# Rebuilding one of nine bilinear weights inside a matmul, and a last convolution cut into 32 by 32 tiles

## The diff under test

Only eight of the nine products are stored and loaded back, in 16 partitions to a group instead of 18. The other two partitions of each group hold 1.0, set once by GpSimd, and the place matrix puts them at the ninth neighbour, with -1 there from each of the other eight: the nine weights sum to 1. GpSimd still makes nine products. Within a partition of the rows the order is now tap, then pair of lines (it was pair, then tap); the offset loads (L503) name their partitions in that order.

The last convolution now multiplies on sixteen tiles of 32 by 32 (image by quad of the unit's lines) with 112 columns each, where it had four tiles of 64 by 64 with 224 columns each; its sums lie in four PSUM banks instead of two, and so it waits for all copies of the turned windows. The loads of x1 and the stores of the output are cut to fit: four transfers each a unit, of 928 and 896 byte runs, instead of two.

```diff
-        w_dram = scratch("w_scratch", (HALVES * DU, IB, JJ, OBACK * PART))
+        w_dram = scratch("w_scratch", (HALVES * DU, IB, SENT, OBACK * PART))
-        rows = instead(P, 2, NPAIR, TAPS * PART)
+        rows = instead(P, 2, TAPS, NPAIR * PART)
...
-                            ap=[[LY * OROW, NPAIR], [OBLK, TAPS], [1, OBLK]])).then_inc(offsets_in[a], 16)
+                            ap=[[OBLK, TAPS], [LY * OROW, NPAIR], [1, OBLK]])).then_inc(offsets_in[a], 16)
...
                                      weight[:, b, :, :, h * PART:(h + 1) * PART].rearrange(
-                                         "p y x n -> p (y x) n")).then_inc(weight_stored[b], 16)
+                                         "p y x n -> p (y x) n")[:, 0:SENT, :]).then_inc(weight_stored[b], 16)
...
-                        sp.dma_start(rows[first:first + JJ * 2, :, :, :].rearrange("p b q n -> p b (q n)"),
+                        sp.dma_start(rows[first:first + SENT * 2, :, :, :].rearrange("p b t n -> p b (t n)"),
...
-                for h in range(2):
-                    sp.dma_start(x1_back[h * 2 * C:(h + 1) * 2 * C, a, :].rearrange("p (q n) -> p q n", q=IP),
+                for j in range(QUADS):
+                    sp.dma_start(x1_back[j * C:(j + 1) * C, a, :].rearrange("p (b n) -> p b n", b=IB),
...
+                    sp.wait_ge(ones_set, 1)
                     load_rows(0)
...
+            nc.gpsimd.memset(rows.rearrange("p b t n -> p (b t n)"), 1.0).then_inc(ones_set, 1)
...
-                    for half in range(2):
-                        for q in range(IP):
-                            r, c = slice(q * 2 * C, (q + 1) * 2 * C), slice(half * 2 * C, (half + 1) * 2 * C)
-                            mm = pe.matmul(ps[c, 6 + q, 0:acc_n], w3[r, k, :],
-                                           some(sampled[r, :], k * LINE + (half * HALF + ky) * PART + kx,
-                                                (PART, HALF), (1, HALF_W)), start=(k == 0), stop=(k == TAPS - 1))
+                    for j in range(QUADS):
+                        for b in range(IB):
+                            r, c = slice(b * C, (b + 1) * C), slice(j * C, (j + 1) * C)
+                            mm = pe.matmul(ps[c, 4 + b, 0:acc_n], w3[r, k, b % 2 * C:(b % 2 + 1) * C],
+                                           some(sampled[r, :], k * LINE + (j * LY + ky) * PART + kx,
+                                                (PART, LY), (1, HALF_W)), start=(k == 0), stop=(k == TAPS - 1))
...
                     if j == 0 and not first:
-                        pe.wait_ge(turned_act, 2 * t + 1)
+                        pe.wait_ge(turned_act, 2 * (t + 1))
+                        pe.wait_ge(turned_dve, t + 1)
...
+        if jy * NJ + jx < SENT:
+            place[:, ly, (jy * NJ + jx) * 2 + quad, lx, quad, ly + NJ - 1, lx + NJ - 1] = -1
```

## What the kernel has to compute

```python
x = x + _L0_conv_ref(_gn(x), w_bin, w1x1, b1x1, gamma, beta)
x = x + _L1_conv_ref(_gn(x), w_off, b_off, w, b)

def _L1_conv_ref(x, w_off, b_off, w, b):
    offset = conv2d(x, w_off, b_off, STRIDE, PAD)      # dy, dx of each of 9 taps and pixel
    return deform_conv2d(x, offset, w, b)

# in deform_conv2d, for each of the 9 taps k = (ki, kj)
py = base_y[None, :, None] + ki * DIL + off[:, k, 0]
px = base_x[None, None, :] + kj * DIL + off[:, k, 1]
samples.append(bilinear_sample(x_t, py, px))
...
out = jnp.einsum('kbhwc,ock->bohw', sampled, weight.reshape(O, C, K * K))
```

## Baseline

| what | before |
|---|---|
| time, median of 3 (lowest to highest) | 1603.31 us (1602.0 to 1604.51) |
| the profiled execution: its time, and its span | 1612.89 us, 1611.1 us |
| TensorE (PE) busy | 1298.0 us, 81% |
| VectorE / ScalarE / GpSimd busy | 925.7 / 580.9 / 680.6 us |
| chain that ended last | PE 46%, DMA 25%, SyncE's queue 17% |
| ScalarE idle ahead of L815, ended by the landing of o_back | 32.3 + 29.1 us |
| idle of PE ahead of L1330 (offset and first convolutions), ended by GpSimd's mixing (L680) | 114.3 us |
| granted PE clock in 700 to 1500 us; in 1026.6 to 1029.1 us | 0.95; 0.50 |
| DMA share and rate in 700 to 1500 us | 0.69, 143 GB/s |

### One profiled run, no edit

How to read it: one execution, slowest core, us unless ns; L and a number is a source line. 1 busy time by engine, 2 the same in 40 slices (tenths; PEclk the granted TensorE clock), 3 DMA queues, 4 the chain that set the end, 5 groups by cost and what they waited for, 6 DMA issues and landing times.

```text
span 1611.1 us, 71586 instructions
## 1 busy us (share of the span) xinstructions
PE 1298.0 (81%) x30612; PEld 796.9 (49%) x30613; DVE 925.7 (57%) x1215; ACT 580.9 (36%) x755; POOL 680.6 (42%) x510
## 2 busy tenths in 40 slices
PE   0899999409995997688888888988988888889932
PEld 0455455203331332356666666666666666656711
DVE  4556654576763542456656665666656656666752
ACT  1000000131110220355555555555555555554411
POOL 3545454107643756043454454454354354444000
PEclk9999999759997999689989999999999989999965
DMA  9900000174556228556767666767667767668300
GB/s 251 340 0 0 0 0 0 58 267 132 156 168 228 61 65 247 104 104 145 144 139 149 142 136 142 143 140 150 138 135 152 141 134 153 140 137 159 89 12 7
DMA packets 227595, 201.73 MB, mean 125 GB/s; under 512 B 182804, under 2 KB 202350, under 8 KB 227314
## 3 DMA queue, kind: packets, MB, share of 16 engines
q1 hardware_dynamic: 226450, 186.93, 50.2%
q10 hardware_dynamic: 528, 13.70, 2.0%
q0 software_dynamic: 592, 0.83, 0.2%
HBM read 101.90 MB, written 99.52 MB: 125 GB/s over the span
## 4 chain that ended last, share of the span: by engine, by line
PE 46%; DMA 25%; SPq 17%; issue 6%; DVE 4%; ACT 1%; POOL 1%; ACTq 1%; DVEq 0%; POOLq 0%
PE ps L1330 29%; DMA images<-w_scratch 9%; DMA w_scratch<-images 8%; SPq L513 7%; PE ps L1392 6%; PE ps L1370 6%; SPq L503 4%; SPq L523 4%; PE ps L1382 2%; DMA o_back<-l_scratch 2%; DMA early<-in_x 2%; DMA l_scratch<-mixing 1%; DMA images<-in_x 1%; DMA g_scratch<-images 1%; PE ps L1355 1%
## 5 line engine op out<-in xcount | busy, mean ns | idle before, releaser
L1330 PE MATMUL ps<-mixing,kernels 128*128 128x448 f32 (+1 forms) x1344 | 519.5, 550 | 120.3 <-POOL mixing L680 114.3
L1330 PEld LDWEIGHTS ps<-mixing,kernels 128*128 128x128 f32 (+1 forms) x1344 | 227.2, 170 | 411.4 <-issue 283.4
L680 POOL TENSOR_TENSOR mixing<-images 128x560 f32 (+1 forms) x224 | 273.8, 1253 | 300.3 <-PE ps L1330 130.1
L1382 PE MATMUL ps<-images,early 32*32 32x108 f32 x18560 | 281.1, 273 | 17.5 <-issue 7.0
L703 POOL COPY windows<-strips 128x640 f32<-128x640 f32 x116 | 81.4, 733 | 492.9 <-PE ps L1355 492.9
L1382 PEld LDWEIGHTS ps<-images,early 32*32 32x32 f32 x18560 | 241.2, 106 | 71.2 <-issue 59.8
L1164 DVE COPY images<-ps 128x720 f32<-128x720 f32 x177 | 160.7, 908 | 194.9 <-PE ps L1370 193.9
L1392 PE MATMUL ps<-images,w 64*64 64x224 f32 x4176 | 257.6, 379 | 0.0
L1370 PE MATMUL ps<-images,place_sb 18*64 18x180 f32 x5664 | 161.9, 337 | 99.2 <-ACT images L837 55.6
L1159 DVE COPY images<-ps 128x648 f32<-128x648 f32 x174 | 157.9, 908 | 109.2 <-PE ps L1382 103.1
L782 ACT ACTIVATE early<-ps,chan 128x448 f32<-128x448 f32 (+1 forms) x56 | 35.3, 631 | 474.7 <-PE ps L1330 455.9
(11 more groups left out here) (103 smaller groups left out, 724.2 us busy)
## 6 DMA issues: line engine op xcount, KB each, us to landing
w_scratch<-images SPq DMA_DIRECT2D x232, 151.9 KB
images<-w_scratch SPq DMA_DIRECT2D x232, 151.9 KB
strips<-g_scratch SPq DMA_DIRECT2D x29, 581.0 KB, 7.0
kernels<-x_scratch SPq DMA_DIRECT2D x58, 232.0 KB, 6.4
x_scratch<-images SPq DMA_DIRECT2D x28, 464.0 KB, 2.8
images<-in_x SPq DMA_DIRECT2D x8, 1568.0 KB, 15.1
early<-in_x SPq DMA_DIRECT2D x28, 448.0 KB, 3.8
out<-mixing SPq DMA_DIRECT2D x55, 224.0 KB, 3.8
```

The costliest lines, as they stand in the source:

```text
L680: nc.gpsimd.tensor_tensor(mixed[:, a, i, :].rearrange("p (r x) -> p r x", r=LINES), lines(images, g, n, one), lines(images, g, n, other), ...
L1330: mm = pe.matmul(conv_ps[a][0:m, i, :], kernel, mixed[:, a, i, ky * W // 2:ky * W // 2 + HALFC], start=(ky == 0), stop=(ky == 2))
L1382: mm = pe.matmul(dst, turned[q, w, c], hats[q, at:at + SLOTS], start=True, stop=True)
```

## Timing with the edit

Faster: a run takes 4.3% less time than it did.

The kernel after took 1533.44 us (median of 4, 1529.18 to 1537.53) beside 1602.65 us for the kernel before on the same chip: a ratio of 0.9566, 95% interval 0.9533 to 0.9599. The profiled execution has a span of 1527.4 us.

The account below looks back on a forecast made before the run. TensorE was taken as busy for most of each step, waiting for late hats (55.6 us in 800) and rows (35.5 us). Terms -20 - 15 - 10 + 20 + 2, about -23 us, gave 1580 us, range 1548 to 1622 us.

Parts of the forecast that it names:

- 15 us for the offsets: ScalarE's waits for offsets to land, which make TensorE wait for hats: some 15 us expected to go.
- 20 us for the rows: TensorE's waits for rows of weights, 35.5 us in 800: some 20 us expected to go.
- a cost of 10 us for the tiles: Small convolution tiles: 10 us saved at half clock against about 20 us of longer instruction waits on TensorE.
- the offsets queue behind those loads, so they too land earlier: Offset loads: expected earlier behind row loads cut from 5.55 us to between 4 and 5 us.
- longer waits for instructions: TensorE, given 216 more matmul instructions a step, was to wait about 20 us longer for instructions.
- The loads of rows: Loads cut from 36 runs to 32, dividing evenly over 16 DMA engines: 5.55 us to between 4 and 5 us.
- The stores: Stores cut from nine products to eight: 6.36 us on the chain to shrink by a ninth, 0.7 us.
- a gain of 10 us at half clock: Convolution thirds at half clock: 0.8 us saved in each of perhaps a dozen, 10 us.
- the third was sized right: Convolution third at full clock: to keep its length, 1.37 us before, as 96 similar sampling instructions need 1.38 us.
- the forecast 1.7: Convolution third at half clock: 96 small tiles to take about 1.7 us at 17 ns apiece, beside 2.52 us.
- The memset: Memset on GpSimd: to add about 2 us where GpSimd holds the offset convolution.

## Review

### Why the prediction was wrong

The forecast was 1580 us, 1548 to 1622, for a kernel that took 1533.4 us beside 1602.7 before. The direction was right and the size far off, and every larger part was mis-sized. Added one after the other, and taken by the ratios to the kernel before, the reordered offset loads brought 63 us, the eight products 48 us, and the small tiles cost 41 us, which is 70 us in all. The forecast had 15 us for the offsets, 20 us for the rows and a cost of 10 us for the tiles.

**The main cause: how the offset loads are cut.** In the kernel before, each load of 18 rows of 3.7 KB from DRAM names its source as 2 by 9 rows; in the kernel after as 9 by 2. With that order alone, put into the kernel before, the time fell from 1598.8 to 1536.5 us. With the old order kept and each load issued as two loads of nine rows, it fell to 1535.1 us. The waits say how: ScalarE's wait for the offsets' landing fell from 61 us to 0.1 us or less with the order and to 6 us with the split loads, and with it went TensorE's wait for the hats (the placed weights) that ScalarE copies behind it, 55.6 us in 800. The 62 us are not these 55.6 us alone. With the new order a mean step lost 0.99 us in the stretch with the wait for hats, 0.20 us in the last third of the convolution behind it and 0.32 us in sampling, and gained 0.39 us in the stretch with the wait for rows, 1.16 us less in all. In the old form four such loads, 65 KB each, were 6.4 to 6.9 us in landing where they lay on the chain; from their last issue they took 7.3 to 7.6 us (medians) in the kernel before, 3.3 us with the new order and 4.0 to 4.2 us split. The Trainium skill, "DMA: Bandwidth & Descriptors", section "Why a DMA increments its semaphore by 16 and not by 1", has the rule: a transfer runs on the largest number of engines, 16 at most, that divides the slowest size of both its patterns. By it the old form ran on 2 engines, the new one and the split one on 9. The traces agree: a load updates its semaphore 3 times in the old form and 10 times in both others, in each case one more than the rule's number of engines.

**The step that failed** was "the offsets queue behind those loads, so they too land earlier", with 15 us for ScalarE's wait. The offsets were late by their own form and not by the queue ahead of them: with that form alone changed and the stores and loads of rows as before, all of the 55.6 us went. The diff showed the reordered sizes, and the prediction passed over them as a mere order of partitions.

**Sampling was to slow down, and sped up.** The forecast had some 20 us of longer waits for instructions. A mean step's sampling took 5.02 us before, 4.37 us after. With the new order of the offset loads alone it already takes 4.70, with the split loads 4.70 too, and at full clock it fell from 5.12 to 4.70 us: in the kernel with large tiles and nine products, the slow offset loads also held up TensorE's sampling. With small tiles and eight products they did not: with the old order put back into the kernel after, sampling at full clock took 4.34 us beside 4.31. So the other 0.3 us came with the small tiles (4.64 us with large ones in their place), and they are no gain: a bubble of 0.4 us came ahead of sampling (0.42 us in the mean at full clock, 0.07 with large tiles). Why the slow loads tell on sampling in one kernel and not in the other, whether through the fetching of instructions or otherwise, no run here shows.

**The rows.** The forecast took 20 us off the wait for rows; it went from 35.5 to 30.4 us. That is not because eight products are worth little, and this term too was mis-sized. With nine of them put back into the kernel after, the wait was 60.7 us and the time 1586.6 us, 53 us more; with large tiles and the new order, eight took 1489.3 us where nine took 1536.5. The wait for offsets had been hiding the wait for rows: with the order alone the latter rose to 59.8 us, and the eight products brought it back. Two waits in one step don't add up; each is covered by the other, and the value of shortening one was read from its own row only. The loads of rows shortened to about 5 us, as forecast: a load of 18 partitions updates its semaphore 10 times and one of 16 partitions 16 times, and by the rule above they run on 9 and on 16 engines. The stores, 5.3 to 7.4 us where 5.8 and 6.4 us stood before, did not shorten, and update their semaphores 13 times with nine products and with eight. What eight products bring while the offset loads are slow was not run.

**The small tiles.** The forecast had a gain of 10 us at half clock against those 20 us of instruction waits, so a cost of 10 us. At full clock the third was sized right: 1.41 us beside 1.37. At half clock (1.2 GHz, a granted clock of 0.5) it takes 2.02 us, not the forecast 1.7, beside 2.52; but there is little half clock left to gain on, the mean granted clock in 700 to 1400 us being 0.98 of 2.4 GHz after and 0.94 before. In the whole kernel the small tiles cost 44 us: with large tiles put back the kernel took 1489.3 us. With nine products it is much the same: 1586.6 us with small tiles and 1536.5 us with large ones. The small tiles' x1 loads and output stores in four pieces are not the reason, as the large tiles with four such pieces took 1488.1 us. Undisturbed steps show 12.55 us against 12.17, mostly (0.31 us) ahead of the first third, where TensorE waits for all turned windows; times 58 this makes 22 us, and 9 us more stand in the wait for rows. The mean steps are 13.58 us and 12.94 us, 36 us over 57 steps, so the other 5 us of them are in disturbed steps; a part of it may be the granted clock, which in 700 to 1400 us is 0.98 with small tiles and 0.99 with large ones. The rest of the 44 us is the uncertainty between occasions: the two spans are 39 us apart, and by the ratios to the kernel before it is 41 us.

**The memset**, forecast at 2 us, shows no cost. The first turned windows come at 652.9, 653.8 and 655.2 us in the three kernels with quick offset loads and no memset, and at 652.9, 654.9 and 655.1 us in the three with it. They come at 661.7 us in the kernel before and at 659.9 us in the kernel after with the old order, so the quick loads win some 5 to 9 us there too.

### What to carry to other kernels

Look at the leading size of every transfer's pattern, on both sides, before its bytes: the same 18 rows written as 2 by 9 or as 9 by 2 were worth 62 us of 1600 here, and the page of the profile shows it only as an engine that waits for a small load to land. The trace shows it as the number of updates that one load makes on its semaphore, 3 or 10. Where two waits meet in one step, shortening the visible one uncovers the other, so price them together: here the first alone brought 62 us and both, with large tiles, 109 us. And smaller tiles that keep every matmul stage as long as it was can still cost: here their sums took two more PSUM banks, and where TensorE waits for these an undisturbed step of 12.55 us became 0.31 us longer. Time them alone, since a large gain beside them hides it.

### What the runs showed of the hardware that was not expected

Sampling is the same 320 instructions in every kernel. With large tiles and nine products it took 5.12 us at full clock beside the slow offset loads and 4.70 us beside quick ones; with small tiles and eight products it took 4.34 and 4.31 us.

The DMA engines' busy share does not tell how fast bytes move. In 700 to 1400 us it was 0.69 at 143 GB/s in the kernel before and 0.77 at 156 GB/s with the offset loads reordered, so both rose. In the kernel after it was 0.85 at 148 GB/s, and with nine products put back, in loads of 18 partitions, 0.74 at 147 GB/s: the same rate at a lower share, and yet 53 us more.

Two stages of 32 by 32 tiles in a row, the last third and sampling, have a bubble of 0.42 us between them in the mean at full clock, in all three kernels that have small tiles; with 64 by 64 tiles ahead of sampling it is 0.06 to 0.07 us in all five others. The profile names no releaser for it, and what it is stays open.
